# A graph layer with layer norm on one core: indirect gathers and look-ups without a bound on their indices

**Profile.** One profiled execution on the slowest core, in us unless ns is written; L12 is line 12 of the kernel. 1 busy time (PEld: TensorE's weight loads), 2 busy tenths in 40 slices (PEclk: granted clock), 3 DMA queues, 4 the chain that ended last, 5 costly groups with the idle time before them and its releaser, 6 DMA issues.

```text
span 1345.8 us, 16629 instructions
## 1 busy us (share of the span) xinstructions
PE 766.5 (57%) x3665; PEld 513.9 (38%) x3665; DVE 1086.6 (81%) x3835; ACT 797.8 (59%) x2074; POOL 1017.5 (76%) x1004
## 2 busy tenths in 40 slices
PE   1867001111222222232209999999999999998930
PEld 0433000000111111121106667677767767765630
DVE  8999899999999999999985666666666666665650
ACT  0001677777787777777785555555555556554650
POOL 6787777777777777777776777777777777777775
PEclk9998555555666666666659999999999999999975
DMA  5322999999999999999973333333344333433221
GB/s 214 125 66 76 346 388 371 361 381 369 356 375 369 381 341 351 358 344 351 344 290 93 96 101 106 110 108 109 109 114 115 114 113 115 116 112 110 90 95 64
DMA packets 85708, 287.58 MB, mean 214 GB/s; under 512 B 27598, under 2 KB 42641, under 8 KB 60776
## 3 DMA queue, kind: packets, MB, share of 16 engines
q1 hardware_dynamic: 30056, 116.45, 25.6%
q10 hardware_dynamic: 14368, 102.81, 18.4%
q0 software_dynamic: 41184, 67.26, 17.0%
HBM read 168.44 MB, written 128.85 MB: 221 GB/s over the span
## 4 chain that ended last, share of the span: by engine, by line
DVE 46%; PE 37%; DMA 8%; POOL 4%; issue 2%; ACT 2%; ACTq 0%; POOLq 0%; DVEq 0%
PE ps L831 20%; DVE bst L646 16%; DVE xy L623 14%; PE ps L803 6%; PE ps L792 6%; DMA out_dram<-xd,rix 4%; DVE mv L639 3%; DVE oh_hi L607 3%; DVE oh_lo L605 3%; PE ps L816 2%; POOL out_dram L389 2%; PE ps L825 2%; DMA xy<-in_x_dram 2%; ACT xy L435 2%; DMA out_dram<-xy 2%
## 5 line engine op out<-in xcount | busy, mean ns | idle before, releaser
L435 ACT ACTIVATE xy<-xy,nmr,rstd 128x256 f32<-128x256 f32 (+1 forms) x783 | 404.2, 587 | 159.8 <-DVE nmr L631 159.8
L379 POOL DMA_INDIRECT look<-degree_root_table,tix x396 | 394.5, 996 | 120.6 <-issue 120.0
L792 PE MATMUL ps<-xs,match 128*1 128x256 f32 x394 | 124.3, 398 | 468.0 <-ACT xs L476 372.3
L831 PE MATMUL ps<-w_sb,ab 128*128 128x256 f32 x1584 | 390.3, 402 | 0.0
L831 PEld LDWEIGHTS ps<-w_sb,ab 128*128 128x128 f32 x1584 | 308.5, 200 | 66.8 <-issue 24.8
L646 DVE BATCH_NORM_STATS2 bst<-xy 128x6 f32<-128x256 f32 (+1 forms) x783 | 262.6, 412 | 0.0
L360 POOL DMA_INDIRECT xs<-in_x_dram,rix x198 | 205.4, 1037 | 60.4 <-issue 57.7
L389 POOL DMA_INDIRECT out_dram<-xd,rix x198 | 199.1, 1006 | 65.0 <-issue 56.7
L370 POOL DMA_INDIRECT xd<-in_x_dram,rix x198 | 202.5, 1023 | 60.3 <-issue 60.3
L623 DVE TENSOR_TENSOR xy<-xy,ps 128x2048 f32<-128x2048 f32 x98 | 219.9, 2244 | 5.1 <-DMA xy<-in_x_dram 5.1
L792 PEld LDWEIGHTS ps<-xs,match 128*1 128x1 f32 x394 | 17.7, 81 | 520.5 <-issue 520.0
(11 more groups left out here) (77 smaller groups left out, 914.6 us busy)
## 6 DMA issues: line engine op xcount, KB each, us to landing
xy<-in_x_dram SPq DMA_DIRECT2D x97, 1024.0 KB, 8.6
out_dram<-xy ACTq DMA_DIRECT2D x97, 1024.0 KB, 8.5
kr<-edge_keys SPq DMA_DIRECT2D x99, 128.0 KB, 3.3
look<-degree_root_table,tix POOLq DMA_INDIRECT x396, 6.0
xs<-in_x_dram,rix POOLq DMA_INDIRECT x198, 2.9
xd<-in_x_dram,rix POOLq DMA_INDIRECT x198
out_dram<-xd,rix POOLq DMA_INDIRECT x198, 2.4
xy<-in_x_dram SPq DMA_DIRECT2D x1, 672.0 KB, 9.0
```

The lines of the kernel that those rows point to most:

```text
L379: nc.gpsimd.indirect_dma_start(look[:, t, k:k + 1], None, table, bass.IndirectOffsetOnAxis(ap=tix[:, t, k:k + 1], axis=0), bounds_check=la ...
L435: ins = nc.scalar.activation(xy[0:pc, slot, r, :], xy[0:pc, slot, r, :], ACT.Identity, scale=rstd[0:pc, slot, r:r + 1], bias=nmr[0:pc, slo ...
L792: nc.tensor.matmul(ps_c, match[:, t // 2 % NM, t % 2, 0:1], xs[:, t % KX, :], start=True, stop=True).then_inc(s_csum, 1)
L831: last = nc.tensor.matmul(acc, ab[:, q % NA, m, h, k, :], w_sb[:, m, k, :], start=False, stop=(h == 1 and m == 1 and k == KB - 1))
```

**Starting point.**

- median of 3 runs: 1345.02 us (1344.88 to 1347.33)
- the profiled execution's own time: 1347.59 us
- its span: 1345.8 us
- PE busy: 766.5 us (57%)
- DVE busy: 1086.6 us (81%)
- ACT busy: 797.8 us (59%)
- POOL busy: 1017.5 us (76%)
- chain that ended last: DVE 46%, PE 37%, DMA 8%, POOL 4%

**Task.**

```python
out_deg = maximum(segment_sum(ones, src, n), 1.0)
in_cnt = segment_sum(ones, dst, n)
t1 = feat @ W1
msg = t1[src] + feat[src] * feat[dst] @ W2
msg = msg / (sqrt(out_deg[src]) * sqrt(out_deg[dst]))[:, None]
agg = segment_sum(msg, dst, n)
embed = where(in_cnt[:, None] > 0, t1 + agg, 0)
embed = leaky_relu(embed + b, 0.01)
embed = embed / maximum(norm(embed, axis=1), 1e-12)
out = layernorm(x + embed)          # eps 1e-5, no scale or shift
```

**Change tried.** No index of a gather or look-up lies out of range any more, and these 792 indirect DMAs are issued without a bound. Source and destination indices are cut off at N - 1; the scatters get an index list of their own, six, with the skipping index in it, and keep the bound. The first row of the look-up indices is the entry of a node that does not exist, whose root is 1. Since every lane of xs, xd and look is now written by a gather, the memsets of xd, of one row of xs and of one row of look are gone, and with them the waits on the first two. The gathers of xd now also fetch the rows that were skipped.

```diff
+    ONE = N % LO * HI + N // LO
+        six = sb("six", [P, TILES, 1], I32)
...
-            nc.gpsimd.memset(xd[:, :, :], 0.0).then_inc(s_xd_zero, 1)
-            last_entry = pool.to_reg(TABLE - 1)
...
                     nc.gpsimd.indirect_dma_start(
-                        xs[:, t % KX, :], None, x, bass.IndirectOffsetOnAxis(ap=rix[:, t, 0:1], axis=0),
-                        bounds_check=last_row, oob_is_err=False).then_inc(s_xsin[t % 8], 16)
+                        xs[:, t % KX, :], None, x, bass.IndirectOffsetOnAxis(ap=rix[:, t, 0:1], axis=0)).then_inc(s_xsin[t % 8], 16)
...
                     nc.gpsimd.indirect_dma_start(
-                        xd[:, t % KD, :], None, x, bass.IndirectOffsetOnAxis(ap=rix[:, t, 1:2], axis=0),
-                        bounds_check=last_row, oob_is_err=False).then_inc(s_xdin[t % 8], 16)
+                        xd[:, t % KD, :], None, x, bass.IndirectOffsetOnAxis(ap=rix[:, t, 1:2], axis=0)).then_inc(s_xdin[t % 8], 16)
...
                             look[:, t, k:k + 1], None, table,
-                            bass.IndirectOffsetOnAxis(ap=tix[:, t, k:k + 1], axis=0),
-                            bounds_check=last_entry, oob_is_err=False).then_inc(s_look[g % NL], 16)
+                            bass.IndirectOffsetOnAxis(ap=tix[:, t, k:k + 1], axis=0)).then_inc(s_look[g % NL], 16)
...
-                        out, bass.IndirectOffsetOnAxis(ap=rix[:, t, 1:2], axis=0), xd[:, t % KD, :], None,
+                        out, bass.IndirectOffsetOnAxis(ap=six[:, t, 0:1], axis=0), xd[:, t % KD, :], None,
                         bounds_check=last_row, oob_is_err=False).then_inc(s_scat[p % 4], 16)
...
-            nc.gpsimd.memset(xs[0:1, 0, :], 0.0).then_inc(s_xd_zero, 1)
-            pool.wait_ge(s_xd_zero, 2)
...
-            nc.vector.tensor_copy(rix[:, :, 0], cols[:, 0, :])
+            nc.vector.tensor_scalar(rix[:, :, 0], cols[:, 0, :], float(N - 1), None, ALU.min)
+            nc.vector.tensor_scalar(rix[:, :, 1], cols[:, 1, :], float(N - 1), None, ALU.min)
...
-            nc.vector.scalar_tensor_tensor(out=rix[:, :, 1], in0=same[:, :], scalar=float(SKIP),
+            nc.vector.scalar_tensor_tensor(out=six[:, :, 0], in0=same[:, :], scalar=float(SKIP),
                                            in1=cols[:, 1, :], op0=ALU.mult, op1=ALU.add).then_inc(s_rix, 1)
...
-            setup(nc.vector.tensor_copy(hilo[:, :, :, :], hilo_i[:, :, :, :]))
-            nc.vector.memset(look[0:1, :, :], 1.0).then_inc(s_rix, 1)
+            nc.vector.tensor_copy(hilo[:, :, :, :], hilo_i[:, :, :, :]).then_inc(s_rix, 1)
...
-                setup(nc.vector.memset(tix[0:1, :, :], SKIP))
+                setup(nc.vector.memset(tix[0:1, :, :], ONE))
...
-            pe.wait_ge(s_xd_zero, 2)
```

More of the change, by code:

```diff
@@ L193, in gnn_resnorm @@
         s_zero = sem("s_zero")
-        s_xd_zero = sem("s_xd_zero")
         s_look_one = sem("s_look_one")
```

**After the run.** The kernel now needs 1.2% less time.

The changed kernel takes 1328.2 us (median of 4 runs, 1327.45 to 1331.25), the kernel before 1345.08 us (1344.88 to 1347.33): a ratio of 0.9875 (95% interval 0.9856 to 0.9894), so 16.9 us or 1.25% faster. The two profiled executions lie a little further apart (1347.59 and 1328.16 us, spans 1345.8 and 1326.3 us), because the one of before was 2.5 us above its median.

What follows compares the result with a forecast made beforehand. The prediction took GpSimd's descriptor work on 990 indirect DMAs to bound the kernel. From 1345.0 us it took 6.4 us for the earlier start without the memset and 1.4 us for missing bounds: 1337 us, range 1320 to 1342 us.

Steps and rivals of the forecast that it cites:

- GpSimd's descriptor work bounds the kernel: Whole kernel: 990 indirect DMAs, each about 1.0 us of work and 0.3 us of issue, some 1,300 of 1,345.8 us.
- the first scatter divides it: At about 707 us scatters wait for the last dense store, 4.91 us idle; only 276 unbounded DMAs lie behind it.
- the second term: Behind the 707 us wait: 276 indirect DMAs without a bound save 5 ns each, 1.4 us in the sum.
- the memset: At the start: without the 13.74 us memset of xd, index rows set the pace and the dense stage starts 6.4 us earlier.
- the first gather moves with the dense stage: At the start: dense stage and first gather both start about 6.4 us earlier, and the store releasing the scatters moves too.
- what the DMAs ahead of the wait save is lost: Ahead of the 707 us wait: savings on 516 unbounded DMAs vanish in the wait for the last dense store.
- The sum: Whole kernel: 1345.0 less 6.4 for the memset and 1.4 for the missing bounds gives 1337.2 us.
- The feared slower case: All 792 DMAs: an unbounded one takes 60 ns longer, scatters start 20 us later, 1382 us in all; slower at 0.07.

**Why the prediction was right in direction and wrong in size.**

**The cause.** The kernel got 16.9 us faster mainly because an indirect DMA without a bound takes GpSimd some 50 ns less (the median look-up 944 ns against 997), and GpSimd issues 276 of these gathers in the stretch behind the first scatter, where it works without a break up to the last scatter (no pause between two of its DMAs is longer than 0.32 us, in this kernel or in the one before). That stretch went from 634.1 to 620.2 us. With the bounds taken off and the memset of xd kept, the kernel took 1332.59 us beside 1345.97, 13.4 us of gain; with the memset taken off and the bounds kept it took 1345.39 us, a gain that the runs can't tell from none.

| | time, us | first scatter, us | span behind it, us |
|---|---|---|---|
| before | 1345.08 | 711.66 | 634.1 |
| bounds off, memset kept | 1332.59 | 710.29 | 619.9 |
| memset off, bounds kept | 1345.39 | 709.02 | 634.2 |
| memset off, only look-ups without bound | 1341.37 | 705.08 | 635.0 |
| memset off, only gathers without bound | 1329.56 | 708.73 | 621.4 |
| both (the change) | 1328.2 | 706.08 | 620.2 |

The first column holds medians, the other two come from the one profiled execution of each (span less start of the first scatter). On the chips of these runs the kernel before took 1345.97 us beside the second, third and fifth line and 1345.26 us beside the fourth.

**Right: GpSimd's descriptor work bounds the kernel, and the first scatter divides it.** The last column depends on nothing but the bound of the gathers. When four and then eight gathers were moved ahead of the wait into idle time, the time fell to 1323.70 and 1318.23 us, about 1.25 us for each, though TensorE's last products came no earlier. So the chain of the page before, which puts 37% of the span down to TensorE and 4% to GpSimd, does not tell what the kernel would gain from.

**Wrong: the size of the second term.** The prediction put 5 ns for each of the 276 DMAs without a bound, 1.4 us in all, arguing that bounded gathers take the same time whether rows are skipped or not. That observation was right: with valid indices and the bound kept, a gather of xd still had a median of 998 ns. It says nothing about the bound, though, which costs with or without skips. The runs show 13.9 us for this term (634.1 - 620.2, or 50 ns for each of the 276), ten times as much: behind the first scatter the mean gather of xs fell from 1028 to 981 ns and that of xd from 999 to 948 ns. With 35 to 52 ns more for each bounded look-up at 128, 64 and 32 lanes, the price belongs to the instruction and not to its indices. What GpSimd does in that time no run shows. No row of before held an unbounded DMA. The rows bounded its saving only between nothing and the 1 us that a whole DMA takes; the prediction should have kept the price open instead of settling near zero.

**Partly right: the memset.** The prediction put 6.4 us on it, as the dense stage would start that much earlier. VectorE's first cast did run as long as GpSimd's memset, 12.95 us, and takes 0.28 us without it. The index rows were ready for use (rows_f) 4.7 us earlier, not 6.4, because the last of them were issued 0.5 us later than before (11.36 against 10.85) and took 4.2 us from there to use (15.52), not the 2.9 us that the bias load had suggested. In the time, the whole change gained 3.5 us more than the bounds taken off alone (16.9 and 13.4). A memset of half of xd cost nothing (1327.13 us): the cast then ended at 9.82 us, ahead of those rows. The Trainium skill, page "SBUF — State Buffer", section "SBUF: two separate sides", says that VectorE, in some of its modes, and GpSimd lock one shared pair of ports for a whole instruction: whichever starts first has it, and the other one blocks. The casts of 12.95 us beside a 13.74 us memset that began before it, and of 6.11 us beside one of 6.91, agree; that the cast ran in such a mode no run shows.

**Wrong: that the first gather moves with the dense stage, and that what the DMAs ahead of the wait save is lost.** The first gather came only 1.8 us earlier (25.49 against 27.27 us), held by the store of the edge keys. With the memset gone and the bounds kept it came 2.0 us earlier, but 32 of the 100 gathers ahead of the first look-up took over 1.2 us (19 before), so the look-ups began 1.9 us later than before. They ended at 708.7 us, later than the dense stores, and hid the earlier dense stage. With the memset gone, taking the bound off the look-ups alone brought the first scatter from 709.02 to 705.08 us and the time from 1345.39 to 1341.37 us. The two halves of the change need each other for these 3 to 4 us; for the rest of what the look-ups save (some 21 us) the prediction held: 19.08 us of idle time stand ahead of the first scatter now.

**The sum.** Of the 16.9 us between the medians, 13.9 us lie behind the first scatter, by the profiled executions, which leaves 3.0 us ahead of it (the two profiled executions show 5.6 us there, as that of before was a late one). The prediction had 1.4 and 6.4. Its time of 1337 us was 8.8 us too long, though 1328.2 us lies within its 1320 to 1342. The feared slower case, a longer unbounded DMA, had the wrong sign.

**What to carry to other kernels.**

Where an engine that issues DMAs is the one without idle time, count its instructions behind the last wait, and price each of them: some 50 ns on each of 276 instructions were 13.9 of the 16.9 us here. A price that no row shows is to be carried as a range. When two chains meet at a wait with little slack, shortening either of them alone gives little; look which one ends last after the change, and use the idle time that appears (eight gathers moved into it gave another 10 us).

**What the runs showed of the hardware that was not expected.**

GpSimd's indirect DMAs and VectorE's float16 one-hot comparisons fall into step. In the changed kernel the gathers at 30 to 40 us take 1.41 us and start 1.71 us apart, which is four of VectorE's pairs of comparisons (oh_lo and oh_hi), 0.428 us apart:

```profile
30.41 1.40 POOL L369 DMA_INDIRECT xd<-in_x_dram,rix  x1 [0.30 <-issue]
32.12 1.40 POOL L360 DMA_INDIRECT xs<-in_x_dram,rix  x1 [0.31 <-issue]
33.83 1.41 POOL L360 DMA_INDIRECT xs<-in_x_dram,rix  x1 [0.30 <-issue]
```

In the kernel before, at the same time of the run, they take 1.05 us and start 1.35 us apart, and it is VectorE that pays, with every third oh_hi at 0.39 instead of 0.32 us:

```profile
32.79 1.05 POOL L360 DMA_INDIRECT xs<-in_x_dram,rix  x1 [0.30 <-issue]
34.14 1.05 POOL L360 DMA_INDIRECT xs<-in_x_dram,rix  x1 [0.31 <-issue]
```

Which pattern it is changes along a run, and it can cost a few us. With the memset gone and the bounds kept, the 100 gathers ahead of the first look-up were busy for 112.1 us, 32 of them for over 1.2 us each; in the kernel before it was 108.1 us and 19, with the same 0.30 us between two gathers. That the ports which VectorE and GpSimd share are behind this was not tested.

Not every such difference comes from it. From the first gather to the first look-up the changed kernel took 142.4 us (25.49 to 167.90), and the kernel with two more pairs of sources, whose code is the same up to there, 139.2 us (25.98 to 165.13), with 108.4 us of busy gathers in both. The 3.2 us are pauses: late in this stretch, five gathers of xd in the changed kernel waited 0.62 to 1.26 us each for the landing of earlier ones, and in the other kernel one waited 0.56 us. None did in the kernel before, which skipped the repeated rows, nor with the memset gone and the bounds kept, where these rows are fetched as well; so what makes them wait stays open.

Four times fewer lanes made a bounded look-up only 90 ns shorter (1.005 to 0.915 us), so nearly all of its time is a price of the instruction. The page "Perfetto Trace Analysis" of the Trainium skill, section "DMA Instruction — SWDGE (GPSIMD)", says that such a record ends when the descriptors have been generated, not when the data have moved. The page of the changed kernel agrees: a source gather is busy for 1.0 us and lands a median 2.9 us after its issue.
